# Two attention layers and two expert layers: the first four stages put into one program per engine

## The edit

Setup, first attention, first experts and second attention become one block, so that each engine runs from one stage into the next. Where a stage needs what another engine made, it waits for that engine's semaphore. The semaphores of the first two stages are cleared by GpSimd in chunk 4 of the experts, those of the others after the second attention. The zeroed blocks km and vb are made once and used by both attentions. The first 16 copies of keys are issued by two engines instead of one, and eight small loads of setup go to ScalarE's queue. In the experts the fills, the table and the weights of three chunks no longer come behind the scatters of the attention; the loads of rows wait for the scatters themselves. VectorE clears the fill tile, and from chunk 33 on it makes the low parts of h ahead of its search. In the second attention the loads of x1, values and keys of two quads are issued when the experts' first products are done, and VectorE weights and adds the first eight tiles alone, in two operations, without GpSimd. In the build the on-chip buffers of attention and experts are also put in another order.

The diff, with changes of indentation left out:

```diff
 class Kit:
-    def __init__(self, nc, ctx, phase):
-        self.nc, self.ctx, self.phase, self.taken = nc, ctx, phase, []
-        ctx.callback(self.clear)
-
-    def clear(self):
-        if self.taken:
-            self.nc.all_engine_barrier()
-            self.nc.clear_and_free_semaphores(self.taken)
-            self.nc.all_engine_barrier()
+    def __init__(self, nc, sbuf, psum, phase):
+        self.nc, self.sbuf, self.psum, self.phase, self.taken = nc, sbuf, psum, phase, []
...
+def finish(nc, kit):
+    nc.all_engine_barrier()
+    nc.clear_and_free_semaphores(kit.taken)
+    nc.all_engine_barrier()
...
 # setup
             def _(sp):
                 for n, w in enumerate(("L0_xattn_Wq", "L0_xattn_Wk", "L0_xattn_Wv", "L0_xattn_Wo")):
                     sp.dma_start(square[:, n, :], ins[w]).then_inc(in_sem, 16)
-                for n, w in enumerate(("L0_ffn_router_weight", "L1_ffn_gate_weight")):
-                    sp.dma_start(routers[:, n, :], ins[w]).then_inc(in_sem, 16)
...
             def _(dve):
+        for par in range(2):
+            nc.vector.memset(vb[par][:, :, :, :, :], 0.0).then_inc(vb_set, 1)
...
             def _(act):
+        for n, w in enumerate(("L0_ffn_router_weight", "L1_ffn_gate_weight")):
+            nc.scalar.dma_start(routers[:, n, :], ins[w]).then_inc(in_sem, 16)
...
 # attention0, sync engine
                         sp.wait_ge(kt_ready, g + 1)
-                        for h in range(HEADS):
+                if g == 0:
+                    sp.wait_ge(made.km_zeroed, 4)
+                for h in range(HEADS if g else HEADS // 2):
                             own = slice(h * HD, (h + 1) * HD)
                             sp.dma_start(km[g % 2][own, h % HP, :], kt[g % 2][own, :]).then_inc(km_in[g % 2], 16)
...
 # attention0, gpsimd
+            if quad_at(s, 3, PREP) == 0:
+                pool.wait_ge(kt_ready, 1)
+                pool.wait_ge(made.km_zeroed, 4)
+                for h in range(HEADS // 2, HEADS):
+                    own = slice(h * HD, (h + 1) * HD)
+                    nc.gpsimd.dma_start(km[0][own, h % HP, :], kt[0][own, :]).then_inc(km_first, 16)
...
-                for g in range(QUADS - RR, QUADS):
-                    pool.wait_ge(scattered[g % RR], (g // RR + 1) * 16 * TOPK * QUAD)
...
+    made.scattered = [(scattered[g % RR], (g // RR + 1) * 16 * TOPK * QUAD) for g in range(QUADS - RR, QUADS)]
...
 # experts0, sync engine
                 sp.wait_ge(table_ready, 1)
-                load_weights(0)
+        for n in range(WR):
+            load_weights(n)
+        starts = [sp.value_load(table[0:1, 0, n:n + 1], min_val=0, max_val=E * REGION) for n in range(3)]
                 sp.wait_ge(filled, 16 * (E + 1))
+        for sem, value in before.scattered:
+            sp.wait_ge(sem, value)
                 for n in range(3):
-                    load_chunk(n)
-                for n in range(1, WR):
-                    load_weights(n)
+            load_chunk(n, starts[n])
...
 # experts0, gpsimd
-                nc.gpsimd.memset(fill[:, :, 0:D], 0.0).then_inc(fill_ready, 1)
-                nc.gpsimd.memset(fill[:, :, D:].bitcast(I32), TOKENS * TOPK).then_inc(fill_ready, 1)
...
+            if n == 4:
+                nc.clear_and_free_semaphores(before.semaphores)
...
-                for par in range(2):
-                    pool.wait_ge(y_stored[par], 64 * ((N + 1 - par) // 2))
...
 # experts0, vector engine
+        nc.vector.memset(fill[:, :, 0:D], 0.0).then_inc(fill_ready, 1)
+        nc.vector.memset(fill[:, :, D:].bitcast(I32), TOKENS * TOPK).then_inc(fill_ready, 1)
...
                     hidden(n, 3)
+            if n < FIRST_BIT + BITS:
                     search(n, True)
                     low_hidden(n, 2)
                     low_hidden(n, 3)
+            if n >= FIRST_BIT + BITS:
+                search(n, True)
...
 # attention1, sync engine (HEAD = 2 * QUAD)
+        sp.wait_ge(*before.products_done)
+        load_x(0)
+        load_x(1)
+        load_values(0)
+        load_keys(0)
+        load_values(1)
+        load_x(2)
+        load_keys(1)
+        for sem, value in before.y_stored:
+            sp.wait_ge(sem, value)
+        load_y(0)
+        load_y(1)
...
 # attention1, gpsimd
+        pool.wait_ge(*before.weights_ready)
                     n = s + YS
-                    if has(n):
+            if has(n) and n >= HEAD:
...
 # attention1, vector engine
-                for half in range(2):
-                    nc.vector.memset(km[0][:, half * HP // 2:(half + 1) * HP // 2, :], 0.0).then_inc(init, 1)
-                for par in range(2):
-                    nc.vector.memset(vb[par][:, :, :, :, :], 0.0).then_inc(vb_set, 1)
...
+                if n < HEAD:
+                    dve.wait_ge(y_in[g % 2], (g // 2 + 1) * 16)
+                    nc.vector.scalar_tensor_tensor(x, yq[g % 2][:, j, 0, :], c.w[:, 0, n:n + 1], x, ALU.mult, ALU.add).then_inc(half_summed, 1)
+                    dve.wait_ge(half_summed, n + 1)
+                    nc.vector.scalar_tensor_tensor(x, yq[g % 2][:, j, 1, :], c.w[:, 1, n:n + 1], x, ALU.mult, ALU.add).then_inc(x2_ready, 1)
+                else:
+                    dve.wait_ge(ysum_ready, n + 1 - HEAD)
                         nc.vector.tensor_tensor(x, x, yq[g % 2][:, j, 0, :], ALU.add).then_inc(x2_ready, 1)
...
 # build
-        with nc.sbuf_tensor("km_0", [P, HP, QUAD * P], F32) as km0, nc.sbuf_tensor("km_1", [P, HP, QUAD * P], F32) as km1:
-            setup(nc, c, ins, (km0, km1))
-            attention0(nc, c, x, ctx_d, scratch["x1"], scratch["ct"], xe_d, w_d, ins, (km0, km1))
-        experts0(nc, c, xe_d, w_d, y)
-        attention1(nc, c, scratch["x1"], ctx_d, scratch["ct"], y, scratch["rows"], out_d)
+        c.km = kit.ring(2, "km", [P, HP, QUAD * P])
+        c.vb = kit.ring(2, "vb", [P, QUAD, 2, HP, 4 * HD])
+        taken = []
+        with nc.Block() as block:
+            with ExitStack() as sbuf:
+                with ExitStack() as psum:
+                    kit0 = Kit(nc, sbuf, psum, "su")
+                    made = setup(nc, block, kit0, c, ins)
+                with ExitStack() as psum:
+                    kit1 = Kit(nc, sbuf, psum, "at0")
+                    attention0(nc, block, kit1, c, made, x, ctx_d, scratch["x1"], scratch["ct"], xe_d, w_d, ins)
...
+            with ExitStack() as both:
+                kit = Kit(nc, both, both, "ex0")
+                after = experts0(nc, block, kit, c, made, xe_d, w_d, y)
...
+            with ExitStack() as both:
+                kit = Kit(nc, both, both, "at1")
+                attention1(nc, block, kit, c, after, scratch["x1"], ctx_d, scratch["ct"], y, scratch["rows"], out_d)
...
+        nc.all_engine_barrier()
+        nc.clear_and_free_semaphores(taken)
+        nc.all_engine_barrier()
```

More of the change, by code:

```diff
@@ L254, in attention0 @@
+def attention0(nc, block, kit, c, made, x_d, ctx_d, x1_d, ct_d, xe_d, w_d, ins):
     AHEAD, ST, XN = 5, 17, 11
@@ new lines, in attention0 @@
+    pr = kit.ring(2, "pr", [P, HEADS, LEN])
+    pt = kit.ring(2, "pt", [P, HP, P])
+    rden = kit.ring(2, "rden", [P, HEADS])
+    on = kit.ring(2, "on", [P, D])
+    st6b = kit.ring(2, "st6b", [P, 6])
+    mv = kit.ring(2, "mv", [P, 2, QUAD, 2])
+    shifted, rstd, shift = (kit.ring(2, n, [P, 2, QUAD]) for n in ("shifted", "rstd", "shift"))
+    lgs = kit.sb("lgs", [P, P])
+    lq = kit.sb("lq", [P, QUAD, E])
+    same, key = kit.sb("same", [P, QUAD, E]), kit.sb("key", [P, QUAD, E])
+    rest = kit.sb("rest", [P, QUAD, E])
@@ new lines, in attention0 @@
+    first = kit.sb("first", [P, QUAD])
+    mask = kit.sb("mask", [P, QUAD + 1, E], BF16)
+    spots = kit.ring(2, "spots", [P, QUAD + 1, E])
+    own_spot = kit.sb("own_spot", [P, TOPK, QUAD, E])
+    spot = kit.sb("spot", [P, TOPK, QUAD])
+    dest = kit.ring(2, "dest", [P, TOPK, QUAD], I32)
+    xr, res = kit.ring(2, "xr", [P, QUAD, D]), kit.ring(2, "res", [P, QUAD, D])
+    das = kit.ring(DR, "das", [P, 4, P])
+    raw, wout = kit.ring(2, "raw", [P, 4, P]), kit.ring(2, "wout", [P, 2, FF], F32R)
@@ new lines, in attention0 @@
+    rows = kit.ring(RR, "rows", [P, QUAD, 2, D + 1])
+    ta, tb = kit.ps("ta", [P, QW]), kit.ps("tb", [P, QW])
+    da = kit.ps("da", [P, 4, P])
+    db = kit.ps("db", [P, 512])
+    dbo, dbw, dbl = db[:, 0:2 * P], db[:, 2 * P:3 * P], db[:, 3 * P:]
+    sc = [kit.ps(f"sc{i}", [P, HP, LEN]) for i in range(2)]
+    pp = [kit.ps(f"pp{i}", [P, HP // 2, P]) for i in range(2)]
+    x_in, c_in, xr_in = kit.sems(XR, "x_in"), kit.sems(2, "c_in"), kit.sems(2, "xr_in")
+    km_in, vd_in = kit.sems(2, "km_in"), kit.sems(2, "vd_in")
@@ new lines, in km_loads, with weight_piece, pieces_to @@
+    def km_loads(g):
+        return (g // 2 + 1) * 16 * HEADS - (16 * HEADS // 2 if g % 2 == 0 else 0)
+    def weight_piece(s):
+        quad, slot = s // QUAD, s % QUAD
+        if slot == 3 and 0 <= quad < QUADS:
+            return quad
```

(180 more changed lines are left out.)

2620 lines of the change are left out of this document (1212 added, 1408 removed).

## What the kernel has to compute

```python
x = x + _L0_xattn_ref(_layernorm(x), ctx_1024, ctx_1024, Wq, bq, Wk, bk, Wv, bv, Wo, bo)   # 16 heads of 8
x = x + _L0_ffn_ref(_layernorm(x), router_weight, pre_act, gate, post_act)                 # 8 experts, top 2
x = x + _L1_xattn_ref(_layernorm(x), ctx_1024, ctx_1024)                                   # no projections
x = x + _L1_ffn_ref(_layernorm(x), ...)                                                    # 8 experts, top 1
...
# _L0_ffn_ref: the slots of an expert go by falling weight
keep = slot < capacity
kept_w = sw / jnp.maximum(token_wsum[st], EPS)
expert_out = jnp.einsum('ecd,ehd->ech', pre * jax.nn.silu(gate), ff_post_act_weight)
out = jnp.zeros((T, DMODEL), x.dtype).at[st].add(updates)
```

## Baseline

| what | us |
|---|---|
| median of 3 runs (1266.51 to 1271.65) | 1269.4 |
| the profiled execution: its time | 1268.5 |
| the profiled execution: its span | 1266.5 |
| TensorE busy | 1008.4 (80%) |
| VectorE busy | 835.3 (66%) |
| ScalarE busy | 814.2 (64%) |
| GpSimd busy | 696.7 (55%) |

### Its profile

How to read it: one execution, slowest core, us unless ns; L and a number is a source line. 1 busy time by engine, 2 the same in 40 slices (tenths; PEclk the granted TensorE clock), 3 DMA queues, 4 the chain that set the end, 5 groups by cost and what they waited for, 6 DMA issues and landing times. The chain is left out here.

```text
span 1266.5 us, 30051 instructions
## 1 busy us (share of the span) xinstructions
PE 1008.4 (80%) x9736; PEld 699.8 (55%) x9736; DVE 835.3 (66%) x2382; ACT 814.2 (64%) x1555; POOL 696.7 (55%) x1031
## 2 busy tenths in 40 slices
PE   2799898989885059999999998940799999996465
PEld 2356555655553048888888877830455555553154
DVE  4477878787785135656656665534799999984801
ACT  3679798988773036666666665621788899995032
POOL 2021465656567516667666665656767767523363
PEclk9899999999995569999999999985799999997569
DMA  3346464645346276667667656404445545323420
GB/s 87 99 117 178 133 189 122 204 125 176 108 150 208 89 268 221 228 204 228 227 200 231 227 199 198 152 9 123 124 117 141 144 135 150 102 77 101 133 75 25
DMA packets 157656, 190.68 MB, mean 151 GB/s; under 512 B 17009, under 2 KB 124180, under 8 KB 152512
## 3 DMA queue, kind: packets, MB, share of 16 engines
q1 hardware_dynamic: 147136, 168.78, 43.2%
q0 software_dynamic: 10368, 20.02, 4.8%
HBM read 122.32 MB, written 55.66 MB: 141 GB/s over the span
## 5 line engine op out<-in xcount | busy, mean ns | idle before, releaser
L1489 POOL DMA_INDIRECT y<-ex_ys,ex_xe x156 | 153.9, 987 | 128.0 <-ACT ex_ys L1525 90.2
L1570 DVE TENSOR_TENSOR ex_h<-ex_up,ex_sg 128x512 f32<-128x512 f32 x156 | 104.4, 688 | 144.7 <-ACT ex_sg L1538 144.7
L415 POOL DMA_INDIRECT xe<-at_rows,at_dest x128 | 126.6, 989 | 52.2 <-issue 30.4
L1538 ACT ACTIVATE ex_sg<-ex_gp 128x512 f32<-128x512 f32 x156 | 93.6, 601 | 77.4 <-PE ex_up L1839 77.4
L1514 ACT CAST ex_hh<-ex_h 128x512 fp32r<-128x512 f32 x156 | 95.6, 618 | 50.1 <-DVE ex_h L1570 50.1
L1498 POOL TENSOR_TENSOR ex_hl<-ex_h,ex_hh 128x512 fp32r<-128x512 f32 x78 | 99.7, 1311 | 31.9 <-ACT ex_hh L1514 31.6
L1121 PE MATMUL at_sc<-at_km,at_qt 64*64 64x512 f32 x512 | 95.8, 627 | 21.0 <-DVE at_pr L986 12.8
L601 ACT ACTIVATE at_pr<-at_pr 128x1024 f32<-128x1024 f32 x64 | 68.4, 1069 | 57.0 <-DVE at_pr L511 56.9
L1131 PEld LDWEIGHTS at_pp<-held_ident,at_pr 128*128 128x128 f32 x512 | 55.6, 142 | 67.0 <-ACT at_pr L1060 67.0
L692 PE MATMUL at_sc<-km,at_qt 64*64 64x512 f32 x512 | 80.7, 634 | 14.2 <-DVE at_pr L511 8.2
L702 PEld LDWEIGHTS at_pp<-held_ident,at_pr 128*128 128x128 f32 x512 | 54.9, 141 | 60.2 <-ACT at_pr L601 45.6
(11 more groups left out here) (322 smaller groups left out, 2880.6 us busy)
## 6 DMA issues: line engine op xcount, KB each, us to landing
ex_wg<-w SPq DMA_DIRECT2D x39, 1024.0 KB
ex_wo<-w SPq DMA_DIRECT2D x39, 512.0 KB, 3.7
w<-at_wout SPq DMA_DIRECT2D x24, 512.0 KB
ex_xe<-xe SPq DMA_DIRECT2D x39, 258.0 KB, 3.5
at_vd<-at_vq SPq DMA_DIRECT2D x64, 128.0 KB
at_yq<-y SPq DMA_DIRECT2D x16, 512.0 KB
at_vd<-in_ctx SPq DMA_DIRECT2D x32, 256.0 KB
rows<-at_rows SPq DMA_DIRECT2D x16, 512.0 KB, 3.3
```

Source lines behind the costliest of these rows:

```text
L415: nc.gpsimd.indirect_dma_start(xe_d, bass.IndirectOffsetOnAxis(ap=dest[g % 2][:, k, j:j + 1].bitcast(U32), axis=0), rows[g % RR][:, j, k, ...
L1489: nc.gpsimd.indirect_dma_start(y_d, bass.IndirectOffsetOnAxis(ap=xe[n % R][:, j, D:].bitcast(U32), axis=0), ys[n % 2][:, j, :], None, boun ...
L1538: nc.scalar.activation(sg[f % 2][:, :], gp[f % 2][:, :], ACT.Silu).then_inc(silu_done, 1)
L1570: tt(h[n % 2][:, f, :], up[f % 2][:, :], sg[f % 2][:, :], ALU.mult).then_inc(h_done, 1)
```

## Forecast, written ahead of the run

The prediction saw TensorE idle at three joints, paced by one serial chain of loads, barriers and scatters. Savings of 10 + 15 + 15 = 40 us take 1269.4 to about 1230 us, 1215 to 1246 in 8 of 10 cases.

## On the chip

Change in run time: -2.6%.

| what | us |
|---|---|
| median of 4 runs (1234.0 to 1238.64) | 1235.2 |
| the profiled execution: its time | 1234.0 |
| the profiled execution: its span | 1232.3 |

The ratio to the kernel before is 0.9743, with an interval of 0.9723 to 0.9762: 2.6% faster, inside the predicted range. The two medians (1269.1 with a fourth run of the kernel before, and 1235.2) lie 34 us apart; the ratio times 1269 gives 33 us.

The account below looks back on a forecast made before the run.

Parts of the forecast that it names:

- the three joints: Passages into and between stages, where TensorE idles behind serial loads, barriers and scatters; each saving should reach the end, 40 us together.
- The start: Before the first scores at 43.75 us: halved key-copy issues, no barrier and earlier loads and clearing save 10 us.
- the split: Before the first scores: halving the 16 key-copy issues that take one engine 10.82 us gives about 4 us.
- the rest: Before the first scores: the barrier after setup, x loads behind it and vb clearing moved ahead give about 6 us.
- Between attention and experts: Fills, table and three chunks' weights run beside the scatters; queue busy until about 440, first rows at 441 or 442; 15 us.
- Between experts and second attention: From the experts' last scatter to VectorE's first maximum, plus the experts' final product: 15 us from three parts.
- the head: Start of second attention: eight tiles on VectorE and keys loaded early save about 7 us.
- the 4 us of the low parts: End of the experts: low parts ahead of the last search steps bring the final product 4 us forward.
- The doubts: Most doubted: whether the full saving before the first scores survives, and whether transfers beside the scatters slow them.
- The strongest way to the other side: Weight loads and fills delay scatters on shared DMA engines, later queues eat all savings: 1278 us; slower given 0.02.

## Afterwards

### Why the prediction was right, and which of its steps missed

The forecast was 1230 us, from 10 us at the start, 15 between first attention and experts and 15 between experts and second attention. The kernel took 1235.2 us, 2.6% less than before: 33 us by the ratio, 34 by the medians. The way in which it gains, at the three joints, is the one that was forecast; that the total came so near owes something to luck, as misses of both signs partly cancelled.

**The main cause.** Work was moved beside waits: that carries 20 of the 33 us. With the four stages fused into one program per engine but every load, fill and sum left in the old order, the kernel took 1255.7 us, so the barriers, the clearings of semaphores and the clearing of the key and value blocks gave only 12 us. With the fills and weights put back behind the scatters it took 1242.5 us. With the head of the second attention put back (its early loads of x1, values and keys, and the first eight tiles summed by VectorE alone) it took 1241.4 us. That is some 6 us each. With all 16 first key copies back on one engine (2.4 us more) or VectorE's search ahead of the low parts of h again (1.6 less) the time changed by less than its uncertainty of 3 to 4.5 us. So some 7 of the 20 us are not put down to one piece.

**The start, forecast at 10 us: right.** The first scores moved from 43.7 to 32.4 us, 11.3 us. In the fused kernel with the old order they stood at 39.3, and with only the key copies back on one engine at 37.9. So removing the barrier, with the clearing of the value blocks moved ahead, gave 4.5 us, loading x and context during setup 1.4, and splitting the key copies over two engines 5.5, against 4 for the split and 6 for the rest in the forecast. The first attention behind it took no longer than before (367.1 us from first scores to region ends, before 369.3), so nothing was lost there. That all 5.5 us of the split reach the end is not shown: with the keys back on one engine the kernel took 1237.1 us, 2.4 more, with overlapping intervals.

**Between attention and experts, forecast at 15 us: measured 12.7.** The forecast had the first rows at TensorE 11 us after the last scatter; it was 13.1 us. Its sum counted the transfers ahead of the rows, but put nothing down for what they do to the scatters. The sync engine saw the scatters landed 6.3 us after the last one's issue, and the first rows then reached TensorE 6.8 us later, behind the weights of three chunks. With the weights of chunks 1 and 2 put behind the rows, those two were 4.8 and 2.7 us, and the kernel took 1230.2 us. The fills and weights beside the scatters still pay: with them behind the scatters the first rows came at TensorE 21.7 us after the last scatter. The Trainium skill, DMA: Bandwidth & Descriptors, section Queues, rings and completion order, has each DMA engine consume the descriptors of one ring in order and take turns between the rings; it also says that a semaphore's increment lands only after every earlier write of that engine, across its queues. By that rule the rows must wait for weights issued ahead of them, and the trace agrees (6.8 us against 2.7). That the increments hold back scatters too is in line with 3.7 us from the last issue to the next step where nothing ran beside the scatters against 6.3 us here, though no run separates it from plain sharing of bandwidth.

**Between experts and second attention, forecast at 15 us: the joint alone gave 14.1, but one of its three parts failed.** The forecast was 4 us for the barrier, 7 for the head, and 4 for making the low parts of h (what is left of it after rounding) ahead of the last search steps. Fusing gave 6.3 us (from 40.7 to 34.4 between the last scatter and VectorE's first maximum), the head another 7.7 (26.6). The first two came out larger, by 3.1 us together. That was luck for the sum, since the 4 us of the low parts did not come: with the old order alone put back, the kernel took 1234.0 us, the same as the changed kernel within the noise. The order does what was said of it in the last two chunks, 26.3 us without and 20.4 with it. What the forecast left out is chunk 33, the first in which it applies: TensorE there needs a count from VectorE's search, which now comes after two low parts, and the chunk takes 16.1 us instead of 11.2. These are TensorE's waits in the kernel before, from chunk 33 to the end of the experts (total us, times, longest):

```profile
PE ex_yt L1774 <- issue: 8.5, 2, 6.1
PE ex_spare L1825 <- DVE ex_cnt L1634: 1.6, 1, 1.6
```

In the changed kernel the waits for the low parts (the rows with "issue") fell from 8.5 to 3.1 us, and the one for the search rose from 1.6 to 4.1 us. So 2.9 us less were waited. But TensorE's granted clock fell too, as these stretches of the changed kernel show (start and end, length, busy time of PE, PEld, DVE, ACT and POOL, then PEclk, DMA share and GB/s):

```profile
763.00:769.80 6.80, 5.40 (x16) 4.43 (x17) 4.10 (x8) 1.67 (x3) 1.97 (x2) 0.50 0.22 83
817.60:824.40 6.80, 5.46 (x12) 3.80 (x12) 4.38 (x9) 0.46 (x1) 3.97 (x4) 0.50 0.59 126
```

From within the wait of 4.1 us (it ended at 764.40) the clock stood at 0.50 for 6.8 us, at 1.2 GHz instead of 2.4, and from within the one of 3.1 us for 6.8 us more; before, this part of the experts had one such stretch of 6.8 us. Chunks 33 to 38 together took 66.9 us against 65.4 before. How much the clock takes back differs from kernel to kernel: in the four other kernels that make the low parts ahead of the search those six chunks took 62.4 to 64.8 us, and chunk 32 took 13.4 instead of 11.9. Chunks 32 to 38 together took 79.5 and 79.6 us in the two fused kernels with the old order, and 75.8 to 78.7 in the five with the new one.

**The experts, which the forecast left unchanged: 4.3 us longer, and the length goes with the clock.** 1.5 us of it are those last chunks. The first product comes 1.4 us later after the first transpose, at the same waits, since the clock stood at 0.50 for 8.3 us from there on, before for 5.6 (stretches as above, of the changed kernel and of the one before):

```profile
430.45:438.70 8.25, 6.76 (x20) 5.32 (x21) 2.95 (x6) 3.05 (x4) 0.00 (x0) 0.50 0.06 24
```

```profile
456.66:462.30 5.64, 4.15 (x14) 3.29 (x15) 1.95 (x4) 2.46 (x3) 0.00 (x0) 0.50 0.98 386
```

From the first transpose to the last scatter, the changed kernel and the four others that make the low parts ahead of the search took 400.0, 398.7, 396.9, 395.9 and 395.6 us, with the clock at 0.50 for 22.0, 20.3, 15.6, 12.8 and 12.1 us of it; the kernel before took 395.7, with 12.5. These are one profile each, and why the clock stood low longer in some is open. The 4.3 us are therefore no fixed price of the change. The 32 chunks between add 1.4 us at full clock: chunk 4 took 10.3 us against 9.4, and it holds the clearing of the first two stages' semaphores on GpSimd; the steady chunks took 9.52 us each, where before they took 9.36 and 9.50 in turn. The fused kernel in the old order has the same 9.52 and 10.3, so none of the moved work makes them. Whether the clearing itself or the place of the buffers does was not tried.

**The doubts.** That transfers beside the scatters slow them was right in kind: the weights of two chunks cost 1.4 us in landing, besides 4.1 us in the queue. The strongest way to the other side, that all three terms are eaten further on and the kernel takes 1278 us, did not come: the second attention's first maximum stood 36.0 us earlier, and 34.2 of them reached the end.

### What to carry to other kernels

Removing the barrier between two stages gives a few microseconds, here 4 to 6 at each, of which 12 in all reached the time; the larger part comes only when the next stage's loads, clears and tables are then really started beside the last wait of the stage before. In a queue that runs in order, issue first what the next engine will need first: weights for later chunks in front of the first rows cost 4.1 us in the queue here. Before work is put ahead of a search or a count, look for the reader that waits for it in the same chunk, not only at the end of the stage. And a difference of a few microseconds between two profiles is checked for stretches at the lower clock before it is put down to the code.

### What the runs showed of the hardware

A scatter was seen landed at different distances from its issue (from the last scatter's start to the sync engine's next transfer). Attention to experts: 3.7 us with nothing beside the scatters, 4.8 with fills and one chunk's weights, 6.3 with fills and those of three chunks. Experts to second attention: 2.2 us with nothing beside them, 2.1 to 2.7 where the early key copies were issued by 0.3 us after the last scatter at the latest, 3.7 and 3.8 where they went on until 1.6 and 2.4 us after it (the kernels with the first rows ahead of the weights of chunks 1 and 2, and with the first attention's key copies on one engine).

Eight of the first attention's key copies, all of one shape, took 4.33 us to issue on GpSimd and 5.53 us on the sync engine beside it, and 16 took 10.8 us on the sync engine alone: 0.69 us each beside GpSimd and 0.68 alone, so the sync engine was not slowed. GpSimd alone was not measured.

In the changed kernel TensorE's waits late in the experts, of 4.1 us for the search's count and of 3.1 for the last low parts, each went with 6.8 us at a granted clock of 0.50. The same waits had other prices in other kernels. In the kernel without the second attention's early loads (the head undone) the first of them was 3.0 us long and cost 3.4 us at 0.50, and a wait of 2.0 us a chunk earlier also cost 3.4; the same wait of 2.0 us in the changed kernel, and of 2.2 in the one before, cost none. The wait of 3.1 us for the last low parts cost 3.4 us at 0.50 with the rows ahead of the weights, and none with the head undone or with the keys on one engine. The stretch of the kernel with the head undone that holds it (start and end, length, busy time of PE, PEld, DVE, ACT and POOL, then PEclk, DMA share and GB/s):

```profile
814.00:826.00 12.00, 7.92 (x37) 5.76 (x35) 8.39 (x14) 5.34 (x10) 9.45 (x9) 1.00 0.06 15
```

Runs of one kernel differ in the same way: with the keys on one engine the fastest took 1234.6 us at a mean granted clock of 0.927 and the slowest 1239.5 at 0.919, and the changed kernel took 1234.0 at 0.923 and 1238.6 at 0.919.
